# A vision tower on one core: earlier turn of the last tokens, class token's layers in other banks

## The diff under test

Nothing of the arithmetic changes but that the class token's relu is made of a multiplication, an addition and a maximum on DVE, for all pairs at once, and no longer of four activations on ACT. Orders, banks and waits change:

- PE: k_eT goes in front of t_o7 and writes PTp[0]; c_l1 in front of `layer1(0, 2)`, into PTp[1]. q_lf, c_l2 and `e2_turn` go in front of `layer1(0, 3)`. `layer1(1, 2)` goes from before the turn of the weights to behind `weight_rows(3)`.
- `weight_rows(i)` writes Sp[i % 2], no longer Sp[1 - i % 2]; waits are set to match.
- ACT: the copies of e2cT and f64 go in front of `last_sq` of half B; `e2t_copy` in front of `h1_pair(0, 3)`; `h1_pair(1, 2)` behind the copies of the weights' rows.
- DVE: k_e2 goes in front of the last tile's `last_add`; three new steps c_hs, c_ha, c_h1 stand between `last_e` of A and of B.

```diff
@@ ACT
             h1_half(0, 0, 0)
+            act.wait_ge(pe_steps, nth("k_eT", 1))
+            copy(e2cT[:, :], PTp[0][0:64, 128:136]).then_inc(act_steps, 1)
+            copy(f64[:, :], PTp[0][0:64, 144:272]).then_inc(act_steps, 1)
             last_sq("B", slice(QG, NT))
             h1_half(0, 0, 1)
             h1_pair(0, 1)
-            act.wait_ge(pe_steps, nth("k_eT", 1))
-            copy(e2cT[:, :], M0[0:64, 128:136]).then_inc(act_steps, 1)
-            copy(f64[:, :], M0[0:64, 144:272]).then_inc(act_steps, 1)
             h1_pair(0, 2)
-            act.wait_ge(pe_steps, nth("c_l1", 1))
-            for p in range(NPAIR):
-                act.activation(h1c[:, p, :], M0[:, 352 + 8 * p:360 + 8 * p], ACT.Relu, bias=c1[:, p:p + 1],
-                               scale=s1[:, p:p + 1]).then_inc(act_steps, 1)
+            e2t_copy(b, M1)
             h1_pair(0, 3)
-            e2t_copy(b, M1)
-            h1_pair(1, 0)
             act.wait_ge(dve_steps, nth("q_sub", 1))
             act.activation(gl9[:, :, :], gl9[:, :, :], ACT.Exp).then_inc(act_steps, 1)
-            h1_pair(1, 1)
+            h1_pair(1, 0)
             act.wait_ge(pe_steps, nth("q_wT", 1))
...
-            h1_pair(1, 2)
+            h1_pair(1, 1)
             for i in range(NPAIR):
                 act.wait_ge(pe_steps, nth("q_bc", i + 1))
-                copy(WB[:, 2 * i:2 * i + 2, :], Sp[1 - i % 2][:, :].rearrange("p (e s) -> p e s", e=2)).then_inc(act_steps, 1)
+                copy(WB[:, 2 * i:2 * i + 2, :], Sp[i % 2][:, :].rearrange("p (e s) -> p e s", e=2)).then_inc(act_steps, 1)
...
+            h1_pair(1, 2)
             act.wait_ge(pe_steps, nth("c_l3", 1))
@@ DVE
             last_ss("A", A)
+            dve.wait_ge(pool_steps, nth("k_rstd", 1))
+            dve.tensor_scalar(e2c[:, :], ccx[:, :], clsS[:, 11:12], None, ALU.mult).then_inc(dve_steps, 1)
             dve.wait_ge(pe_steps, nth("t_o7", 1))
             last_add(NT - 1, M0[:, 128:128 + D])
...
-            dve.wait_ge(pool_steps, nth("k_rstd", 1))
-            dve.tensor_scalar(e2c[:, :], ccx[:, :], clsS[:, 11:12], None, ALU.mult).then_inc(dve_steps, 1)
...
             last_e(0, A).then_inc(dve_steps, 1)
+            dve.wait_ge(pe_steps, nth("c_l1", 1))
+            dve.tensor_tensor(h1c[:, :, :], PTp[1][:, 352:384].rearrange("p (a n) -> p a n", n=8), bc(s1, 8), ALU.mult).then_inc(dve_steps, 1)
+            dve.wait_ge(dve_steps, nth("c_hs", 1))
+            dve.tensor_tensor(h1c[:, :, :], h1c[:, :, :], bc(c1, 8), ALU.add).then_inc(dve_steps, 1)
+            dve.wait_ge(dve_steps, nth("c_ha", 1))
+            dve.tensor_scalar(h1c[:, :, :], h1c[:, :, :], 0.0, None, ALU.max).then_inc(dve_steps, 1)
             last_e(1, B).then_inc(e2_done, 1)
@@ PE
-                if (b, p) in ((1, 3), (2, 0)):
-                    pe.wait_ge(act_steps, nth("q_bcc", 6 - p if b == 1 else 4))
+                if (b, p) in ((1, 2), (1, 3)):
+                    pe.wait_ge(act_steps, nth("q_bcc", p + 1))
...
             def weight_rows(i):
-                if i == 0:
-                    pe.wait_ge(h1_done, 12)
-                elif i == 1:
-                    pe.wait_ge(h1_done, 14)
+                if i < 2:
+                    pe.wait_ge(h1_done, 10 + 2 * i)
                 else:
                     pe.wait_ge(act_steps, nth("q_bcc", i - 1))
                 for r in range(2):
                     rows = slice(64 * r, 64 * r + 64)
-                    ins = pe.matmul(L1p[1 - i % 2][r], pick[rows, i, :, :], wT[rows, :], **ON)
+                    ins = pe.matmul(L1p[i % 2][r], pick[rows, i, :, :], wT[rows, :], **ON)
...
             layer1(0, 0)
+            pe.wait_ge(dve_steps, nth("k_e2", 1))
+            pe.transpose(PTp[0][0:64, 128:136], e2c[:, :], ident[0:8, 0:8])
+            pe.matmul(PTp[0][0:64, 144:272], e2c[:, :], onesf[0:8, 0:128], **ON).then_inc(pe_steps, 1)
             pe.wait_ge(act_steps, nth("t_u7c", 1))
             pe.matmul(M0[:, 128:128 + D], UT[:, 3 * 128:CH], WVT[:, :], **ON).then_inc(pe_steps, 1)
             layer1(0, 1)
-            layer1(0, 2)
-            pe.wait_ge(dve_steps, nth("k_e2", 1))
-            pe.transpose(M0[0:64, 128:136], e2c[:, :], ident[0:8, 0:8])
-            pe.matmul(M0[0:64, 144:272], e2c[:, :], onesf[0:8, 0:128], **ON).then_inc(pe_steps, 1)
             pe.wait_ge(act_steps, nth("q_cmc", 1))
             for p in range(NPAIR):
-                ins = pe.matmul(M0[:, 352 + 8 * p:360 + 8 * p], W1f[0:64, 128 * p:128 * p + 128], e2cT[:, :], **ON)
+                ins = pe.matmul(PTp[1][:, 352 + 8 * p:360 + 8 * p], W1f[0:64, 128 * p:128 * p + 128], e2cT[:, :], **ON)
             ins.then_inc(pe_steps, 1)
-            layer1(0, 3)
+            layer1(0, 2)
             pe.wait_ge(facc_done, NB)
-            pe.wait_ge(act_steps, nth("c_h1", NPAIR))
+            pe.wait_ge(dve_steps, nth("t_h7", 1))
...
+            pe.wait_ge(dve_steps, nth("c_h1", 1))
             for p in range(NPAIR):
...
             e2_turn(b, M1)
-            layer1(1, 0)
+            layer1(0, 3)
             pe.wait_ge(e2t_done, at(NB))
...
             layer2(0, 0)
+            layer1(1, 0)
             layer1(1, 1)
-            layer1(1, 2)
             pe.wait_ge(dve_steps, nth("q_w", 2))
...
             weight_rows(3)
+            layer1(1, 2)
             pe.wait_ge(t_done, 4)
```

More of the change, by code:

```diff
@@ L235, in tower @@
                 bn_row bn_neg bn_neg bn_c2 bn_c2
-                k_exp k_sq t_u46c t_sqA t_u7c t_sqB k_eTc q_cmc c_h1 c_h1 c_h1 c_h1 q_exp q_wTa q_wTc q_bcc q_bcc q_bcc q_bcc c_y""".split(),
+                k_exp k_sq t_u46c t_sqA t_u7c k_eTc q_cmc t_sqB q_exp q_wTa q_wTc q_bcc q_bcc q_bcc q_bcc c_y""".split(),
             "dve_steps": """c_sum c_mean c_cent wef_done wef_done wef_done c_ss c_e0 c_w00p c_w00
                 bn_bo k_max k_max2 k_neg k_p0 k_tot k_rc k_a0 k_sum k_mean k_cent k_ss
-                t_sumA t_meanA t_centA t_h46 t_h46 t_h46 t_ssA t_h7 t_meanB t_centB t_ssB k_e2 t_e
+                t_sumA t_meanA t_centA t_h46 t_h46 t_h46 t_ssA k_e2 t_h7 t_meanB t_centB t_ssB t_e c_hs c_ha c_h1
                 q_lga c_m c_m q_lgb q_mx q_sub q_sum q_rc q_w q_w q_wc q_wTd q_wbc""".split(),
-            "pe_steps": """a_ready bn_T c_e0T c_vec bn_rows q_bo k_r0T t_u46 t_o46 t_u7 t_o7 k_eT c_l1 q_lf c_l2 q_lg
+            "pe_steps": """a_ready bn_T c_e0T c_vec bn_rows q_bo k_r0T t_u46 t_o46 t_u7 k_eT t_o7 c_l1 q_lf c_l2 q_lg
                 q_wT q_bc q_wb q_bc q_bc q_bc c_l3 c_tr""".split(),
```

## The computation

```python
h = _L0_tok_ref(x, W)                                   # (8, 1024, 64)
h = concatenate([cls_tok, h], axis=1)                   # (8, 1025, 64)
h = h + attn(layernorm(h), WQ, WK, WV)                  # causal
x = layernorm(h)
feat = mean(x, axis=0)
w = softmax(feat @ Wr + br)                             # (1025, 8)
a = relu(bn(einsum('bfd,edh->bfeh', x, W1) + b1, g1, be1, m1, v1))
a = relu(bn(einsum('bfeh,ehk->bfek', a, W2) + b2, g2, be2, m2, v2))
y = einsum('bfeh,ehd->bfed', a, Wo) + bo
h = h + einsum('bfed,fe->bfd', y, w)
```

## The kernel as it stood

| | |
|---|---|
| median of 3 runs | 412.62 us (412.02 to 415.12) |
| profiled execution | 414.74 us, its span 412.8 us |
| granted TensorE clock, mean of the span | 0.956 |
| PE busy | 374.7 us (91%), 2718 instructions |
| PEld busy | 174.4 us (42%) |
| DVE busy | 271.5 us (66%) |
| ACT busy | 201.0 us (49%) |
| POOL busy | 118.8 us (29%) |
| DMA | 20.42 MB, 49 GB/s over the span |

### Its profile

How to read it: one execution, slowest core, us unless ns; L and a number is a source line. 1 busy time by engine, 2 the same in 40 slices (tenths; PEclk the granted TensorE clock), 3 DMA queues, 4 the chain that set the end, 5 groups by cost and what they waited for, 6 DMA issues and landing times.

```text
span 412.8 us, 8111 instructions
## 1 busy us (share of the span) xinstructions
PE 374.7 (91%) x2718; PEld 174.4 (42%) x2718; DVE 271.5 (66%) x589; ACT 201.0 (49%) x389; POOL 118.8 (29%) x201
## 2 busy tenths in 40 slices
PE   5887899999999999999999888967899999999985
PEld 3554244445345344444434436424563433333332
DVE  3132667778878878868968869698314466565575
ACT  1033255455455546546546536445745666556521
POOL 6050202405515415424324325236302800000000
PEclk9989699999999999999999969998958999999999
DMA  7989801901900900900000000000000011001112
GB/s 159 222 146 228 173 3 33 172 0 37 170 2 18 187 0 3 200 0 0 0 2 0 2 1 2 0 1 2 0 2 2 1 27 27 7 21 27 27 27 51
DMA packets 29101, 20.42 MB, mean 49 GB/s; under 512 B 12392, under 2 KB 28944, under 8 KB 29072
## 3 DMA queue, kind: packets, MB, share of 16 engines
q1 hardware_dynamic: 28464, 19.91, 24.1%
q10 hardware_dynamic: 608, 0.12, 0.2%
HBM read 17.93 MB, written 2.10 MB: 49 GB/s over the span
## 4 chain that ended last, share of the span: by engine, by line
PE 80%; issue 7%; DVE 6%; ACT 3%; DMA 2%; ACTq 1%; POOL 0%; DVEq 0%; POOLq 0%
PE Sp L1200 15%; PE PTp L1215 8%; PE Sp L1381 7%; PE PTp L1401 6%; PE MM L1417 6%; PE MM L1154 6%; PE MM L1242 5%; PE MM L1157 5%; PE MM L1249 3%; PE MM L1131 2%; PE PTp L1186 2%; DMA c0B<-in_cls_tok_dram 2%; PE MM L1135 2%; DVE rmax L815 2%; PE MM L1424 1%
## 5 line engine op out<-in xcount | busy, mean ns | idle before, releaser
L815 DVE TENSOR_REDUCE rmax<-Sp 128x1 f32<-128x1024 f32 x64 | 78.2, 1222 | 30.8 <-PE Sp L1200 30.8
L1200 PE MATMUL Sp<-eT,G 64*64 64x512 f32 x512 | 72.3, 630 | 17.5 <-issue 13.9
L526 ACT ACTIVATE PT<-PTp 128x512 f32<-128x512 f32 (+2 forms) x96 | 43.7, 490 | 47.2 <-PE PTp L1215 46.9
L417 POOL TENSOR_SCALAR_AFFINE_SELECT EP<-EP 128x128 f32<-128x128 f32 x64 | 22.7, 355 | 144.8 <-ACT EP L579 144.8
L579 ACT ACTIVATE EP<-Sp,negm 128x128 f32<-128x128 f32 (+3 forms) x64 | 47.7, 745 | 18.6 <-DVE negm L817 18.0
L825 DVE SCALAR_TENSOR_TENSOR EP<-Sp,EP 128x128 f32<-128x128 f32 (+3 forms) x64 | 48.0, 750 | 8.5 <-POOL EP L417 8.2
L1215 PEld LDWEIGHTS PTp<-ident,EP 128*128 128x128 f32 x288 | 32.3, 145 | 43.9 <-issue 37.8
L1215 PE MATMUL PTp<-ident,EP 128*128 128x128 f32 x288 | 46.0, 288 | 3.1 <-DVE EP L825 1.9
L1381 PE MATMUL Sp<-E2T,W1f 64*64 64x512 f32 x256 | 34.2, 637 | 1.2 <-ACT h L688 1.2
L1200 PEld LDWEIGHTS Sp<-eT,G 64*64 64x64 f32 x512 | 15.3, 134 | 44.9 <-issue 44.8
L1242 PE MATMUL MM<-PT,e 128*64 128x512 f32 (+3 forms) x176 | 31.2, 488 | 0.9 <-ACT PT L526 0.7
(11 more groups left out here) (284 smaller groups left out, 600.1 us busy)
## 6 DMA issues: line engine op xcount, KB each, us to landing
XW<-in_x_dram SPq DMA_DIRECT2D x6, 1024.0 KB, 9.3
X<-in_x_dram SPq DMA_DIRECT2D x6, 1024.0 KB, 11.1
out_dram<-xc SPq DMA_DIRECT2D x16, 128.0 KB, 2.0
XW<-in_x_dram SPq DMA_DIRECT2D x2, 576.0 KB, 7.9
X<-in_x_dram SPq DMA_DIRECT2D x2, 576.0 KB, 13.9
XW<-in_x_dram SPq DMA_DIRECT2D x2, 448.0 KB, 11.5
X<-in_x_dram SPq DMA_DIRECT2D x2, 448.0 KB, 13.7
EP<-in_L_tok_W_dram SPq DMA_DIRECT2D x2, 144.0 KB, 2.9
```

What stands on the lines that cost most here:

```text
L526: return act.activation(dst, src, ACT.Copy)
L815: dve.reduce_max(rmax[:, t:t + 1], Sp[t % 2][:, :], AX).then_inc(max_done, 1)
L1200: ins = pe.matmul(Sp[t % 2][64 * s:64 * s + 64, CH * c:CH * c + CH], G[q][rows, 128 * t + 64 * s:128 * t + 64 * s + 64], eT[q][rows, :], **ON)
```

## A guess before measuring

PE was taken to set the pace, with 1.66 us of holes and 13.7 us at half clock. Holes 1.35 plus clock 6.8 less 0.5 gave 7.65 off 414.74, 407.1, forecast as 407.0 us; range 405.4 to 411.4.

## Measured

Change in run time: -1.1%.

The changed kernel took 411.6 us (median of 20 runs, 407.19 to 414.87); the kernel before, run beside it, 415.81 (20 runs, 412.02 to 418.77). The ratio is 0.9893 (95% interval 0.9863 to 0.9922): faster by 1.1%, 4.4 us at this median. The first three runs of the kernel before, whose median of 412.62 the prediction went by, lay low in its spread. The profiled execution went from 414.74 to 407.31 us, its span from 412.8 to 405.2.

The account below looks back on a forecast made before the run.

Parts of the forecast that it names:

- low stretch behind the attention: PE from 298.0 to about 311.7 us: 13.7 us at half speed, up to 6.8 us to be had.
- a held clock: PE's clock stays 1.00 from 288 us to the end of the span: 407.0 us (405.4 to 408.3), chance 0.55.
- rival 1: Clock still falls at 298.0 us, but for 9.5 us, not 13.7: 409.6 us (408.3 to 410.5), chance 0.28.
- hole ahead of layer1(0,2): PE's wait up to 295.50 us for the relu emptying a score bank: shrinks from 1.24 to 0.2 us.
- e2_done: Last tokens' chain on DVE and POOL: done at 298.6 us (298.3 to 299.1) instead of 297.83.
- weights' turn: PE turns the gate's weights at 304.4 us; 305.4 with layer1(1,2) added, against 312.95: 7.6 us gained.
- rival 3: Slower: PE stands at the last tokens' turn waiting for e2_done; 414.4 us, chance 0.09.
- allowance of 0.3 us for the three operations: Class token's three DVE operations may hold POOL another 0 to 0.8 us; 0.3 taken, delaying e2_done.
- I take nothing off for the median: Whole kernel: with the low stretch gone its length no longer counts, so the median is set at 407.0 us.
- a hole of 1.76 us that it had survived at 271.97: PE at 271.97 us: the clock held through this hole among groups with turns, an argument that it would hold.
- Rival 2: Only the holes are gained, the low stretch keeps its 13.7 us: 411.3 us, chance 0.08.
- swapped banks: Score banks for weight_rows, relus and copies shift by one pair: zero cost, 0.5 us if one is tight.

Follow-up runs that it names:

- relu_on_act: Changed kernel with the class token's relu back on ACT as four activations, without the three DVE operations; 410.86 us, ratio 0.9899 to the kernel before.
- after_again: Changed kernel repeated without edits for more executions and another clock trace; 410.87 us, ratio 0.9794 to the kernel before.
- class_only: Kernel before with only the class token's part of the change (k_eT, c_l1 early, relu on DVE); 409.76 us, ratio 0.9848.
- class_warm: class_only plus useless matmuls (two, two, one, three) at tiles 2, 3, 4, 7 of the last image's attention; 412.04 us, ratio 0.9958 to the kernel before.
- before_filled: Kernel before, old order, plus four useless 128 x 128 by 512 matmuls in or near PE's holes and tiny products; 409.32 us, ratio 0.9859.

## Looking back

### Why the prediction was right

The forecast was the clock's: its low stretch behind the attention goes, with the holes. In the profiled execution it did: the clock is 1.00 from 288 to 403 us and low only behind 403.5, where PE has nothing left to do. As for the time, the measured ratio on the 412.62 us that the prediction went by gives 408.2 us, inside 405.4 to 411.4, between the case of a held clock (407.0) and rival 1 (409.6). The median itself, 411.6, is just outside, because both kernels lay higher in the 20 runs than in the first three. (By the means of all 38 and 89 executions the ratio is 0.9902, which gives 408.6.) Step by step, times from the start of the step behind layer1(0,0), 292.81 before and 293.14 after:

| step | forecast | measured |
|---|---|---|
| k_eT ahead of the last output product | 0.47 | 0.48 |
| layer1(0,2) starts | 3.14 | 3.17 |
| c_l1 | 1.05 | 1.06, from its row |
| hole ahead of layer1(0,2) | 0.2 | 0.25 |
| logits and c_l2 | 1.2 and 0.5 | 1.31 and 0.57 |
| e2_done | 5.8 | 5.06 |
| last tokens' turn | 5.94 | 6.07 |
| weights' turn | 11.6 | 11.40 |
| gain up to there, with layer1(1,2) added | 7.6 | 20.14 - 11.40 - 0.91 = 7.8 |
| profiled execution | 407.1 | 407.31 |

**What was off in a term.** e2_done came 0.7 us earlier than forecast: the three operations took 0.18 us each, 0.63 together, and ended before POOL did; L504 took 0.57 us and not 1.06 plus 0.3. So the wait at the turn was none, and rival 3 had a whole us to overcome. The allowance of 0.3 us for the three operations was not due: L504 ended at 296.61 us, before the first of them began at 296.80, and relu_on_act, without them, has the same 0.57 and 1.06 us on POOL. What set L504's length seems to be the work that stood there already: it ended 0.06 us after the feature sum did (296.55), and before the change 0.06 us after `last_e` of half A (296.23). The Trainium skill (GPSIMD Engine Reference, 1. Specifications) names contention of POOL with DVE instructions that have two SBUF inputs. For L504 the numbers agree, 0.57 and 1.06 us beside DVE's sum and `last_e`, which have two such inputs, against 0.20 without. For L506 they show next to nothing, 1.06 us with `last_e` beside its start against 1.01 alone, and no more with the one of the three operations that has two such inputs.

**What was off in the sum.** The 5.6 us between the median and 407.0 became 4.4. It is not in the mechanism of the profiled execution but in how often it occurs. The forecast gave the held clock 0.55 and named its time as the kernel's; in 38 executions 17 lie under every execution of the kernel before (under 411.08), and 21 over 411. How many of the 21 fell behind the attention, and how many for low stretches elsewhere, can't be told, since only one of them has a trace (after_again's, which fell). "I take nothing off for the median" was the weak step: low stretches elsewhere (24 to 32, 48 to 52 and 273 to 281 us in the profile after) stay, in lengths that change from trace to trace, and the base of three runs lay 2.4 us under the mean of 89. That the median's gain is so near the forecast is in part luck: the profiled execution gained 7.4 us, and the forecast got its 5.6 by setting this against a median that lay 2.1 us lower.

**What was weak in the reasons.** That the clock would hold was given 0.55, for the new order's lack of holes and for a hole of 1.76 us that it had survived at 271.97. The second is worth little: in the same trace the clock fell at 240.0, in just such a hole of 1.76 us, and in the profile after it fell at 273.8 behind another. The first is not enough, since after_again's fell in the new order. Nor was the early turn needed for it, as class_only shows.

**The rivals.** Rival 1 came true in part of the executions: after_again's low stretch is 10.1 us where it had 9.5, and 16.13 + 0.91 against 20.14 us is 3.1 us gained where it had 3.4. The reason of the Trainium skill that the prediction named for it (TensorE: Matmul & The Clock Gate, Part 4: PE-mode transpose), that transposes don't count as TensorE being busy, no run here settles, since none had transposes alone. Rival 2 was seen in no trace. Rival 3 was 0.34 us for 1.8 us of delay. That the swapped banks cost nothing holds: 305.87 to 308.15 us from the first spread to the second is 2.28 us, as before (314.27 to 316.55).

### What to carry to other kernels

Look at the granted clock by windows of 1 us before you count instructions: a stretch in which PE is 100% busy may run at half speed, and what ends it may be the order of the work around it, not its amount. A hole that a wait leaves costs more than its length if the clock falls behind it; try to put long-streaming work beside it, or, if none is there, useless work, and measure first what that takes, for class_warm lost with matmuls twice as long as reckoned where PE had no hole. Time such a change in many executions and look at where each lies by its clock, since one trace shows only one outcome, and often that of a fast execution.

### What was not expected

- The change has two halves whose medians each show all of its gain (5.9 and 5.3 us, against 4.4 for both). In the stretch of the traces it is 7.4 and 3.4 of 7.8.
- A matmul of 128 x 128 by 512 columns in float32 takes 0.89 to 1.06 us to the next start at the upper clock (class_warm, before_filled), as much as four of 64 x 64 by 512 (0.91 to 1.02 us). My 0.43 us was an estimate that no row showed.
- The kernel gets faster with more work at 300 us: 3.9 us of useless matmuls brought 6 us by the medians, 4.2 in the stretch.
